# A graph attention layer's edge loop: scores in one PSUM bank, the freed bank used by DVE

## The chip, the cores and the metric

One Trainium2 chip, one core. The metric is the device time of one execution in microseconds. The engines are called PE (TensorE; its weight loads are PEld), DVE (VectorE), ACT (ScalarE), POOL (GpSimd) and SP (SyncE). SBUF is the working memory, PSUM the memory of eight banks, 2 KB per partition each, into which PE writes.

## The reference

A graph of 12500 nodes with 64 features and 212500 edges, sorted by target node; each node has a loop to itself. Two heads of width 64.

```python
h = relu(layernorm(x))                     # then, as "x", into one attention layer:
h1 = layernorm(h) * ln1_g + ln1_b
q, k, v = h1 @ Wq + bq, h1 @ Wk + bk, h1 @ Wv + bv
e = edge_attr @ We                         # 32 attributes per edge
alpha = sum(q[tgt] * (k[src] + e), -1) / 8
a = softmax of alpha over the edges of one target
agg = segment_sum(a * (v[src] + e), tgt)
out = agg @ Wp + bp + h
out = out + gelu(layernorm2(out) @ W1 + b1) @ W2 + b2
return x + out
```

## The kernel before

The edges are cut into tiles of 128 (an edge per partition) and the tiles into 52 chunks of K = 32. For every tile POOL gathers the 64 source features of its 128 edges with one indirect DMA (line 822) into `z`, whose other columns are the edge attributes, brought by SP, and a one. POOL issues 32 such gathers per chunk, one after another, and `z` has room for two chunks: group g (8 tiles) of chunk c may be gathered once PE has summed the same group of chunk c-2 (`tiles_summed`).

Since the edges are sorted by target, a tile touches few neighbouring nodes: a window of W = 32 nodes, one for each pair of tiles. A chunk has NB = 4 blocks of BT = 8 tiles. Which target an edge has within its window is written as a one-hot, `pick`: DVE compares the counting row `iota` (0 to 31, in SBUF, the same in all partitions) with the edge's offset (`rel` for the chunk that is scored, `rel_b` for the chunk that is summed), in `dve_pick` (line 660), 128x256 elements for a block.

Scores. PE multiplies the windows of the normalised nodes by `amat` (line 529), transposes `z` (line 543; ACT brings the result to `zT`, line 629), and multiplies both into a bank of `sc_ps` (line 561): for each edge the scores against all 32 targets of the window, for two heads, 512 columns for a block. `sc_ps` is banks 3 and 4, used in turn by b % 2; PE's wait at line 555 makes block b wait for DVE's reading of block b-2. DVE multiplies the bank by the one-hot into `prod` (line 697) and reduces it to `alpha` (line 701).

A scan over the chunk (`dve_scan`, lines 711 to 752, with small steps of PE between them) turns `alpha` into weights relative to the maximum; ACT takes the exponential, `wexp` (line 636).

Sums. They run one chunk behind the scores, in the same step. DVE makes the one-hot from `rel_b` (line 660) and multiplies it by `wexp` into `wmat` (line 678); PE multiplies `z` by `wmat` (line 572) into `ag_ps`; DVE adds that to the accumulator `acc` in SBUF (line 687).

The order on DVE within a step is written out in `dve_step`: weights of block 0; then for each block the weights of the next one, the scores of this one, and the additions of this one; then the scan. On PE (`pe_step`) it is, for each block, windows and transposes, sums, scores; then its part of the scan. Every engine's queue runs in this order, with semaphores between them.

There is a second version of the edge phase for windows of 128 nodes, without `span`; this graph takes the narrow one. Before the edge phase come the layer norms, the table for the gathers and the lists of indices; the gathers begin while other preparation is still going on. After it comes the node phase (from line 1081 on): projection, second layer norm, the two-layer network, and the output, in 25 groups.

Of the kernel before, what the change touches and what calls it, by code (L numbers as in the profile page):

```python
# [30 lines left out]
ALU = mybir.AluOpType  # L31
# [6 lines left out]
H = 2  # L38
Z = C + CE + 1
P = 128  # L40
# [24 lines left out]
def gnn_kernel(nc, x, src, dst, edge_attr, Wq, bq, Wk, bk, Wv, bv, We, Wp, bp,  # L65
               ln1_g, ln1_b, ln2_g, ln2_b, W1, b1, W2, b2, out):
    ctx = ExitStack()
    with ctx:
        ctx.enter_context(nc.allow_non_contiguous_dma(reason="weight vectors as columns, tile ends"))

        def sb(name, shape, dt=F32):
            return ctx.enter_context(nc.sbuf_tensor(name, shape, dt))

        def sem(name):
            return ctx.enter_context(nc.semaphore(name))
# [21 lines left out]
        at = 3 * NT * C  # L97
# [13 lines left out]
        iota = sb("iota", [P, WIDE])  # L111
# [37 lines left out]
        rel = sb("rel", [P, 2, K])  # L149
        rel_b = sb("rel_b", [P, K])  # L150
# [4 lines left out]
        prod = sb("prod", [P, 512])  # L155
        pick = sb("pick", [P, 256])
        wmat = sb("wmat", [P, 2, 512])
# [15 lines left out]
        banks = [ctx.enter_context(nc.psum_tensor(f"bank{i}", [P, 512], F32)) for i in range(8)]  # L173
        zt_ps, uw_ps, sc_ps, ag_ps, sn_ps = banks[0:2], banks[2], banks[3:5], banks[5:7], banks[7]
# [280 lines left out]
        attrs_in = [sem(f"attrs_in{i}") for i in range(2 * NG)]  # L455
        meta_in = [sem(f"meta_in{i}") for i in range(2)]
        z_ones = sem("z_ones")
        hn_t = sem("hn_t")
        hn_c = sem("hn_c")
        acc_zero = sem("acc_zero")  # L460
# [5 lines left out]
        sc_ready, sc_read, alpha_ready = sem("sc_ready"), sem("sc_read"), sem("alpha_ready")  # L466
        wmat_ready, tiles_summed, acc_added = sem("wmat_ready"), sem("tiles_summed"), sem("acc_added")
# [33 lines left out]
        def edge_phase(W, TB, span=None):  # L501

            BT = 256 // W
            NB = K // BT
            PB = BT // TB
            ZB = min(4, BT)
            HB = BT // ZB
            UN = H * (span or PB * W)

            def windows(eng, keys_ap, b, n=PB):  # L510

                first = 1 + 2 * b * BT
                _, v = nc.values_load_multi_w_load_instructions(
                    keys_ap[0:1, first:first + 2 * TB * (n - 1) + 1:2 * TB], engines=(eng,), min_val=0, max_val=N,
                    skip_runtime_bounds_check_because="dst is a node or the padding's node N")
                return v

            def offset(v, w):
                return nc.s_assert_within(v[w] - v[0], 0, span - W,
                                          skip_runtime_bounds_check_because="every pair of tiles fits a window on this path")  # L520
# [25 lines left out]
            def pe_scores_end(pe, c, par, half, b):  # L546
                cut = [uwin[:, w * H * W:(w + 1) * H * W] for w in range(PB)]
                if span:
                    v = windows(ENG.PE, keys[:, par, :], b)
                    cut = [uwin[:, 0:H * span].rearrange("z (h n) -> z h n", h=H)  # L550
                           [:, :, bass.ds(offset(v, w) if w else 0, W)]
                           for w in range(PB)]
                pe.wait_ge(uw_sb, c * NB + (b + 1))
                if not (isinstance(c, int) and c == 0 and b < 2):
                    pe.wait_ge(sc_read, c * NB + (b - 1))
                for j in range(HB):
                    pe.wait_ge(zt_sb, c * (NB * HB) + (b * HB + j + 1))
                    for i in range(ZB):
                        t = j * ZB + i
                        w = t // TB  # L560
                        last = nc.tensor.matmul(sc_ps[b % 2][:, t * H * W:(t + 1) * H * W],  # L561
                                                zT[:, b % 2, t * T:(t + 1) * T],
                                                cut[w], start=True, stop=True)
                last.then_inc(sc_ready, 1)
# [56 lines left out]
            def act_step(act, c, par, half):  # L621
                for b in range(NB):
                    act.wait_ge(uw_ready, c * NB + (b + 1))
                    if not (isinstance(c, int) and c == 0 and b == 0):
                        act.wait_ge(sc_ready, c * NB + b)
                    nc.scalar.activation(uwin[:, 0:UN], uw_ps[0:Z, 0:UN], ACT.Copy).then_inc(uw_sb, 1)  # L626
                    for j in range(HB):
# [27 lines left out]
                    ins.then_inc(dve_b, 1)  # L655
                    self.dve.wait_ge(dve_b, self.start + self.n)

            def dve_pick(own, offsets, b):

                own.link(nc.vector.tensor_tensor(  # L660
                    pick[:, :].rearrange("p (t w) -> p t w", w=W),
                    iota[:, 0:W].unsqueeze(1).broadcast_to([P, BT, W]),
                    offsets[:, b * BT:(b + 1) * BT].unsqueeze(2).broadcast_to([P, BT, W]), ALU.is_equal))

            def picked():
                return pick[:, :].rearrange("p (t w) -> p t w", w=W).unsqueeze(2).broadcast_to([P, BT, H, W])

            def four(ap):
                return ap.rearrange("p (t h w) -> p t h w", h=H, w=W)

            def dve_weights(dve, own, c, b):
                dve_pick(own, rel_b[:, :], b)
                if b == 0:
                    dve.wait_ge(wexp_ready, c + 1)
                if not (isinstance(c, int) and c == 0 and b < 2):
                    dve.wait_ge(tiles_summed, c * K + (b - 1) * BT)
                w = wexp[:, :, b * BT:(b + 1) * BT].rearrange("p h t -> p t h").unsqueeze(3).broadcast_to([P, BT, H, W])
                nc.vector.tensor_tensor(four(wmat[:, b % 2, :]), picked(), w, ALU.mult).then_inc(wmat_ready, 1)  # L678
                dve.wait_ge(wmat_ready, c * NB + (b + 1))

            def dve_add(dve, c, b, v):
# [8 lines left out]
            def dve_scores(dve, own, c, par, half, b):  # L690
                if b == 0:
                    dve.wait_ge(meta_in[par], half * 64 + 64)
                dve_pick(own, rel[:, par, :], b)
                dve.wait_ge(sc_ready, c * NB + (b + 1))
                if not (isinstance(c, int) and c == 0 and b == 0):
                    dve.wait_ge(alpha_ready, c * NB + b)
                nc.vector.tensor_tensor(four(prod[:, :]), four(sc_ps[b % 2][:, :]), picked(), ALU.mult).then_inc(sc_read, 1)  # L697
                dve.wait_ge(sc_read, c * NB + (b + 1))
                if b == 0 and not (isinstance(c, int) and c == 0):
                    dve.wait_ge(alphaT_ready, c)  # L700
                nc.vector.tensor_reduce(alpha[:, :, b * BT:(b + 1) * BT].rearrange("p h t -> p t h"),  # L701
                                        four(prod[:, :]), X_AXIS, ALU.add).then_inc(alpha_ready, 1)
# [52 lines left out]
            def dve_step(dve, c, par, half, sums=True):  # L755
                start = (c - 1) * per_step + (IN_SCORES + IN_SCAN) if sums else 0
                own = Own(dve, start)
                if sums:
                    dve_weights(dve, own, c - 1, 0)
                for b in range(NB):  # L760
                    if sums and b + 1 < NB:
                        dve_weights(dve, own, c - 1, b + 1)
                    if sums:
                        dve.wait_ge(scan_done, c)
                        nc.vector.memset(spare[:, :], 0.0)
                        v = windows(ENG.DVE, keys_b[:, :], b)
                    dve_scores(dve, own, c, par, half, b)
                    if sums:
                        dve_add(dve, c - 1, b, v)
                dve_scan(dve, own, c, par)  # L770
                assert own.n == (per_step if sums else IN_SCORES + IN_SCAN), own.n

            def vector(dve):
                dve_step(dve, 0, 0, 0, sums=False)
                over_chunks(dve, 1, lambda c, par, half: dve_step(dve, c, par, half), CHUNKS)
                own = Own(dve, (CHUNKS - 1) * per_step + IN_SCORES + IN_SCAN)
                dve_weights(dve, own, CHUNKS - 1, 0)
                for b in range(NB):
                    if b + 1 < NB:
                        dve_weights(dve, own, CHUNKS - 1, b + 1)  # L780
                    nc.vector.memset(spare[:, :], 0.0)
                    dve_add(dve, CHUNKS - 1, b, windows(ENG.DVE, keys_b[:, :], b))
                dve.wait_ge(acc_added, CHUNKS * NB * PB)

            return tensor, scalar, vector

        narrow_phase = edge_phase(NARROW, 2, SPAN)
        wide_phase = edge_phase(WIDE, 1)

        def either(engine, builder, which):  # L790
# [185 lines left out]
        at = [0]  # L976
# [287 lines left out]
```

## Time and profile before

| | |
|---|---|
| device time, median of 3 runs | 2490.54 us (2489.07 to 2493.11) |
| span of the profiled execution | 2489.1 us |
| POOL busy | 1715.3 us |
| PE busy | 1647.7 us |
| DVE busy | 1271.9 us |
| ACT busy | 509.9 us |
| mean granted TensorE clock | 0.651 of full speed |

The span runs from the first to the last instruction of the profiled execution. Busy time counts an engine's instructions and not the waiting between them. A row of a group of instructions has: line, engine, operation, what it writes and reads, shapes, count, then busy time, mean ns of one, and the engine's idle time just before them with what ended it. "issue" stands for idle time in which the engine waited for nothing that the profile shows.

### The profile page before, as it was taken

The page shows a single profiled execution, that of the slowest core. Times are in us where ns is not written, and L with a number is a line of the kernel's source. Part 1 is how long each engine was busy: PE and PEld are TensorE (multiplying, and loading weights), DVE is VectorE, ACT ScalarE, POOL GpSimd, SP SyncE. Part 2 cuts the span into 40 slices and gives each one's busy share as a digit, 9 for nine tenths or more (in the row PEclk, how much of TensorE's full clock was granted, in tenths as well). Part 3 has the DMA queues.
Part 4 walks back from the last instruction along what each step waited for, and adds up shares of the span by engine and source line. Part 5 has one row for each costly group of instructions (what it writes and reads, how often), then busy time and mean ns, then how long its engine had stood idle before and what let it go on. Part 6 is the DMA issues. An engine that isn't in the chain of part 4 may idle for free. (4 is left out here: it accounts for less than half of the span.)

```text
span 2489.1 us, 39552 instructions
## 1 busy us (share of the span) xinstructions
PE 1647.7 (66%) x10601; PEld 1498.1 (60%) x10601; DVE 1271.9 (51%) x3603; ACT 509.9 (20%) x947; POOL 1715.3 (69%) x1761
## 2 busy tenths in 40 slices
PE   1386767666675757566666666666666666656998
PEld 0285657666565656565656565656565666655776
DVE  5745544545454545454544444444545454545664
ACT  2421111111111111111111111111111111113564
POOL 3577777777777777777777777777777777751221
PEclk7656766666676767676767676766666666665555
DMA  5412222222222222222222222222222222210111
GB/s 150 123 32 40 44 38 42 40 40 40 40 40 39 42 37 42 38 42 38 42 39 41 38 42 38 42 41 41 39 42 38 42 40 40 40 24 28 45 45 40
DMA packets 313075, 110.25 MB, mean 44 GB/s; under 512 B 265082, under 2 KB 284662, under 8 KB 313042
## 3 DMA queue, kind: packets, MB, share of 16 engines
q0 software_dynamic: 53248, 54.63, 12.3%
q1 hardware_dynamic: 251492, 49.86, 10.4%
q10 hardware_dynamic: 8302, 5.36, 0.8%
q8 instruction: 16, 0.26, 0.0%
q14 instruction: 17, 0.14, 0.0%
HBM read 96.70 MB, written 13.01 MB: 44 GB/s over the span
## 5 line engine op out<-in xcount | busy, mean ns | idle before, releaser
L822 POOL DMA_INDIRECT z<-table,idx x1664 | 1626.7, 978 | 513.0 <-issue 503.8
L561 PE MATMUL bank<-uwin,zT 97*128 (+1 forms) x3328 | 501.7, 314 | 1.1
L543 PE MATMUL bank<-ident,z 128*97 128x128 f32 x1664 | 318.0, 353 | 267.7 <-DMA z<-table,idx 267.6
L561 PEld LDWEIGHTS bank<-uwin,zT 97*128 97x128 f32 x3328 | 479.5, 229 | 14.1 <-issue 5.2
L697 DVE TENSOR_TENSOR prod<-bank,pick 128x512 f32<-128x512 f32 x208 | 143.8, 691 | 651.6 <-PE bank L561 633.5
L543 PEld LDWEIGHTS bank<-ident,z 128*97 128x97 f32 x1664 | 279.3, 225 | 284.4 <-DMA z<-table,idx 284.4
L572 PEld LDWEIGHTS bank<-wmat,z 128*97 128x97 f32 x3328 | 423.2, 217 | 2.3 <-DVE wmat L678 2.2
L572 PE MATMUL bank<-wmat,z 128*97 128x64 f32 x3328 | 421.6, 296 | 1.8 <-DVE wmat L678 1.8
L629 ACT ACTIVATE zT<-bank 97x512 f32<-97x512 f32 x416 | 237.4, 595 | 373.8 <-PE bank L543 369.7
L687 DVE TENSOR_TENSOR acc<-acc,bank 97x64 f32 x832 | 182.2, 219 | 87.6 <-PE bank L572 2.8
L626 ACT ACTIVATE uwin<-bank 97x256 f32<-97x256 f32 x208 | 79.7, 383 | 623.3 <-PE bank L529 621.8
L529 PE MATMUL bank<-node_room,amat 65*97 x832 | 163.0, 328 | 34.8 <-issue 34.8
L660 DVE TENSOR_TENSOR pick<-iota,rel 128x256 f32<-128x256 f32 x208 | 88.8, 427 | 188.3 <-issue 188.3
L678 DVE TENSOR_TENSOR wmat<-pick,wexp 128x512 f32<-128x512 f32 x208 | 143.9, 692 | 15.4 <-ACT wexp L636 6.6
L701 DVE TENSOR_REDUCE alpha<-prod 128x16 f32<-128x512 f32 x208 | 143.1, 688 | 7.1
L529 PEld LDWEIGHTS bank<-node_room,amat 65*97 65x97 f32 x832 | 120.0, 197 | 44.2 <-issue 44.2
L632 ACT ACTIVATE fade<-drop 1x2 f32<-1x2 f32 x52 | 10.5, 203 | 623.8 <-DVE drop L732 623.8
L1108 POOL TENSOR_TENSOR z<-z,rows 125x256 f32<-125x256 f32 x25 | 18.2, 726 | 153.3 <-DMA z<-in_x 153.3
L1130 PEld LDWEIGHTS bank<-vmat,z 97*125 97x125 f32 x400 | 85.8, 329 | 46.9 <-issue 31.4
L586 PE MATMUL bank<-ident,top 64*1 64x64 f32 x52 | 13.6, 261 | 144.7 <-DVE top L718 144.7
L586 PEld LDWEIGHTS bank<-ident,top 64*1 64x1 f32 x52 | 4.0, 76 | 158.3 <-issue 158.3
L1130 PE MATMUL bank<-vmat,z 97*125 97x65 f32 x400 | 90.3, 419 | 13.3 <-ACT z L1081 13.3
(155 smaller groups left out, 1298.1 us busy)
## 6 DMA issues: line engine op xcount, KB each, us to landing
z<-table,idx POOLq DMA_INDIRECT x1664
z<-in_edge_attr SPq DMA_DIRECT2D x207, 128.0 KB, 2.4
acc<-in_x SPq DMA_DIRECT2D x4, 700.0 KB
h_rows<-acc SPq DMA_DIRECT2D x4, 700.0 KB
table<-acc SPq DMA_DIRECT2D x4, 700.0 KB
z<-h_rows SPq DMA_DIRECT2D x25, 112.0 KB
z<-in_x SPq DMA_DIRECT2D x25, 112.0 KB
out<-wmat SPq DMA_DIRECT2D x25, 112.0 KB
```

The lines of the kernel that those rows point to most:

```text
L529: last = nc.tensor.matmul(uw_ps[0:Z, (w * H + h) * width:(w * H + h + 1) * width], amat[:, h, :], hnT[:, bass.ds(first, width)], start=Tru ...
L543: last = nc.tensor.transpose(zt_ps[bank][0:Z, i * T:(i + 1) * T], z[:, k, :], ident[:, :])
L561: last = nc.tensor.matmul(sc_ps[b % 2][:, t * H * W:(t + 1) * H * W], zT[:, b % 2, t * T:(t + 1) * T], cut[w], start=True, stop=True)
L572: last = nc.tensor.matmul(ag_ps[b % 2][0:Z, w * H * W:(w + 1) * H * W], z[:, par * K + b * BT + t, :], wmat[:, b % 2, t * H * W:(t + 1) * ...
L629: nc.scalar.activation(zT[:, b % 2, j * ZB * T:(j + 1) * ZB * T], zt_ps[(b * HB + j) % 2][0:Z, 0:ZB * T], ACT.Copy).then_inc(zt_sb, 1)
L660: own.link(nc.vector.tensor_tensor(pick[:, :].rearrange("p (t w) -> p t w", w=W), iota[:, 0:W].unsqueeze(1).broadcast_to([P, BT, W]), offs ...
L678: nc.vector.tensor_tensor(four(wmat[:, b % 2, :]), picked(), w, ALU.mult).then_inc(wmat_ready, 1)
L687: nc.vector.tensor_tensor(a, a, ag_ps[b % 2][0:Z, w * H * W:(w + 1) * H * W] .rearrange("p (h w) -> p h w", h=H), ALU.add).then_inc(acc_ad ...
L697: nc.vector.tensor_tensor(four(prod[:, :]), four(sc_ps[b % 2][:, :]), picked(), ALU.mult).then_inc(sc_read, 1)
L701: nc.vector.tensor_reduce(alpha[:, :, b * BT:(b + 1) * BT].rearrange("p h t -> p t h"), four(prod[:, :]), X_AXIS, ALU.add).then_inc(alpha_ ...
L822: pool.indirect_dma_start(z[:, par * K + k, 0:C], None, table, bass.IndirectOffsetOnAxis(ap=idx[:, par, k:k + 1], axis=0))\
L1130: last = nc.tensor.matmul(banks[2 * s + h][0:NP, t * (C + 1):(t + 1) * (C + 1)], st[s][:, h, t, :], vmat[:, h, :], start=True, stop=True)
```

## The change

In the narrow version the scores use one bank only, bank 3 (`SB = 1`); PE's wait before the scores of block b is now for DVE's reading of block b-1. Bank 4 is then free. Its first 32 columns hold a copy of the counting row, made by DVE once ahead of its first step; its next 256 columns hold the one-hot for the weights. So the comparison that makes a one-hot reads the counting row from PSUM and the offsets from SBUF; the one-hot for the scores still goes to `pick` in SBUF, that for the weights goes to bank 4; and the product into `wmat` reads its one-hot from PSUM and `wexp` from SBUF. The scores' product reads the scores from PSUM and `pick` from SBUF, as before. The wide version is as it was.

```diff
@@ edge_phase
+            SB = 1 if span else 2
+            iota_at = banks[4][:, 0:W] if span else iota[:, 0:W]
+            pick_w = banks[4][:, W:W + BT * W] if span else pick[:, :]
@@ pe_scores_end
-                if not (isinstance(c, int) and c == 0 and b < 2):
-                    pe.wait_ge(sc_read, c * NB + (b - 1))
+                if not (isinstance(c, int) and c == 0 and b < SB):
+                    pe.wait_ge(sc_read, c * NB + (b - SB + 1))
...
-                        last = nc.tensor.matmul(sc_ps[b % 2][:, t * H * W:(t + 1) * H * W],
+                        last = nc.tensor.matmul(sc_ps[b % SB][:, t * H * W:(t + 1) * H * W],
@@ dve_pick, picked
-            def dve_pick(own, offsets, b):
+            def dve_pick(own, to, offsets, b):
                 own.link(nc.vector.tensor_tensor(
-                    pick[:, :].rearrange("p (t w) -> p t w", w=W),
-                    iota[:, 0:W].unsqueeze(1).broadcast_to([P, BT, W]),
+                    to.rearrange("p (t w) -> p t w", w=W),
+                    iota_at.unsqueeze(1).broadcast_to([P, BT, W]),
                     offsets[:, b * BT:(b + 1) * BT].unsqueeze(2).broadcast_to([P, BT, W]), ALU.is_equal))
-            def picked():
-                return pick[:, :].rearrange("p (t w) -> p t w", w=W).unsqueeze(2).broadcast_to([P, BT, H, W])
+            def picked(at):
+                return at.rearrange("p (t w) -> p t w", w=W).unsqueeze(2).broadcast_to([P, BT, H, W])
@@ dve_weights
-                dve_pick(own, rel_b[:, :], b)
+                dve_pick(own, pick_w, rel_b[:, :], b)
...
-                nc.vector.tensor_tensor(four(wmat[:, b % 2, :]), picked(), w, ALU.mult).then_inc(wmat_ready, 1)
+                nc.vector.tensor_tensor(four(wmat[:, b % 2, :]), picked(pick_w), w, ALU.mult).then_inc(wmat_ready, 1)
@@ dve_scores
-                dve_pick(own, rel[:, par, :], b)
+                dve_pick(own, pick[:, :], rel[:, par, :], b)
...
-                nc.vector.tensor_tensor(four(prod[:, :]), four(sc_ps[b % 2][:, :]), picked(), ALU.mult).then_inc(sc_read, 1)
+                nc.vector.tensor_tensor(four(prod[:, :]), four(sc_ps[b % SB][:, :]), picked(pick[:, :]), ALU.mult).then_inc(sc_read, 1)
@@ vector
+                if span:
+                    nc.vector.tensor_copy(iota_at, iota[:, 0:W]).then_inc(iota_ok, 1)
+                    dve.wait_ge(iota_ok, 1)
```

## Rows read from the trace of the kernel before

**Rows 1.** The page's first part: busy us (share of the span) and instructions.
```profile
PE 1647.7 (66%) x10601; PEld 1498.1 (60%) x10601; DVE 1271.9 (51%) x3603; ACT 509.9 (20%) x947; POOL 1715.3 (69%) x1761
```

**Rows 2.** Waits of POOL's gathers: us in total, times, longest us.
```profile
POOL z L822 <- issue: 503.8, 1653, 0.3
...
POOL z L822 <- DMA table<-acc: 6.2, 1, 6.2
POOL z L822 <- PE bank L572: 3.0, 10, 0.3
```

**Rows 3.** The gathers: ns min/median/max, first and last start; the page's group.
```profile
L822 POOL DMA_INDIRECT z<-table,idx x1664: 940/944/6018, 92.5 to 2225.0; - x185
...
L822 POOL DMA_INDIRECT z<-table,idx x1664 | 1626.7, 978 | 513.0 <-issue 503.8
```

**Rows 4.** Timeline of a middle chunk, POOL and DVE: start us, us, engine, line.
```profile
1024.38 0.69 DVE L697 TENSOR_TENSOR prod<-bank,pick 128x512 f32<-128x512 f32 x1 [3.15 <-PE bank L561]
...
1027.35 0.69 DVE L678 TENSOR_TENSOR wmat<-pick,wexp 128x512 f32<-128x512 f32 x1
1027.65 1.20 POOL L822 DMA_INDIRECT z<-table,idx  x1 [0.30 <-issue]
...
1029.09 0.42 DVE L660 TENSOR_TENSOR pick<-iota,rel 128x256 f32<-128x256 f32 x1 [0.94 <-issue]
1029.15 1.18 POOL L822 DMA_INDIRECT z<-table,idx  x1 [0.30 <-issue]
...
1029.70 0.69 DVE L697 TENSOR_TENSOR prod<-bank,pick 128x512 f32<-128x512 f32 x1 [0.19 <-DVE pick L660]
```

**Rows 5.** Timeline, gathers that begin inside lines 687 and 697.
```profile
1008.19 1.26 DVE L687 TENSOR_TENSOR acc<-acc,bank 97x64 f32 x4
...
1008.74 0.94 POOL L822 DMA_INDIRECT z<-table,idx  x1 [0.30 <-issue]
...
2211.90 0.69 DVE L697 TENSOR_TENSOR prod<-bank,pick 128x512 f32<-128x512 f32 x1 [3.39 <-PE bank L561]
...
2212.13 0.94 POOL L822 DMA_INDIRECT z<-table,idx  x1 [0.30 <-issue]
```

**Rows 6.** PE's waits for the gathers: all together, and one in the timeline.
```profile
PE bank L543 <- DMA z<-table,idx: 267.6, 75, 7.5
...
1039.74 2.02 PE L543 MATMUL bank<-ident,z 128*97 128x128 f32 x8 [5.54 <-DMA z<-table,idx]
```

**Rows 7.** Timeline, a gather that begins inside the scan of line 718.
```profile
1011.19 0.42 DVE L718 TENSOR_TENSOR_SCAN top<-keep,far 64x128 f32<-64x128 f32 x1
1011.28 1.08 POOL L822 DMA_INDIRECT z<-table,idx  x1 [0.30 <-issue]
```

**Rows 8.** Timeline of the preparation: three late gathers.
```profile
95.14 1.58 POOL L822 DMA_INDIRECT z<-table,idx  x1 [0.30 <-issue]
...
97.03 1.68 POOL L822 DMA_INDIRECT z<-table,idx  x1 [0.30 <-issue]
...
131.48 6.02 POOL L822 DMA_INDIRECT z<-table,idx  x1 [0.30 <-issue]
```

**Rows 9.** Timeline: PE's scores of two blocks, and DVE's product before the second.
```profile
1031.73 1.99 PE L561 MATMUL bank<-uwin,zT 97*128 97x64 f32 x16
...
185.94 0.69 DVE L697 TENSOR_TENSOR prod<-bank,pick 128x512 f32<-128x512 f32 x1
...
187.71 1.95 PE L561 MATMUL bank<-uwin,zT 97*128 97x64 f32 x16
```

**Rows 10.** DVE's groups by form: busy us, mean ns of one, idle before.
```profile
L678 DVE TENSOR_TENSOR wmat<-pick,wexp 128x512 f32<-128x512 f32 x208 | 143.9, 692 | 15.4 <-ACT wexp L636 6.6
L697 DVE TENSOR_TENSOR prod<-bank,pick 128x512 f32<-128x512 f32 x208 | 143.8, 691 | 651.6 <-PE bank L561 633.5 <-DVE pick L660 18.0
...
L660 DVE TENSOR_TENSOR pick<-iota,rel 128x256 f32<-128x256 f32 x208 | 88.8, 427 | 188.3 <-issue 188.3
L660 DVE TENSOR_TENSOR pick<-iota,rel_b 128x256 f32<-128x256 f32 x208 | 87.7, 422 | 15.6 <-DVE keys_b L752 12.9
```

More of the change, by code:

```diff
@@ L457, in gnn_kernel @@
         z_ones = sem("z_ones")
+        iota_ok = sem("iota_ok")
         hn_t = sem("hn_t")
```

## The prediction

> **What bounds the kernel now.** I read the busy table of the page first. POOL is busy for 69% of the span and PE for 66%, DVE for 51% [rows 1]; shares that close settle nothing, so I went on to what each engine waits for. In the list of waits POOL's gathers (line 822, 1664 of them) wait for the table at the start (6.2 us, once), then for "issue" 1653 times at 0.30 us, and for PE only ten times at 0.30 us, which is the same gap under another name [rows 2]. The timeline agrees: between any two of the 1664 gathers lies 0.30 to 0.32 us. So from the first at 92.5 us to the last at 2225.0 us [rows 3] POOL never stands still, and 86% of the span is a sum of 1664 gathers. PE does wait: for the gathers, 75 times, 267.6 us in all, and in a typical chunk of 32 tiles 5.54 us in one piece [rows 6]. Therefore the edge loop ends when POOL ends, and only what makes a gather shorter, or PE and DVE more than some 5 us per chunk longer, moves the time.
>
> Then I asked why the mean gather is 978 ns where the median is 944 [rows 3]. The timeline with POOL and DVE side by side answers it. A gather that begins while DVE is inside a weights' product (line 678) or a one-hot (line 660) is late by what is left of that operation, less about 0.12 us: at 1027.65 DVE is busy until 1028.04, and the gather takes 1.20; at 1029.15 DVE is busy until 1029.51, and it takes 1.18 [rows 4]. All of these read two SBUF tensors. A gather that begins inside the scores' product (line 697, PSUM and SBUF) or inside the accumulation (line 687, SBUF and PSUM) takes 0.94 [rows 5]. I put every gather to the DVE operation that runs 0.06 us after its start, and took its excess over 0.944:
>
> - in line 678: 95 gathers, 18.3 us of excess
> - in line 660 (both uses): 181 gathers, 27.2 us (16.1 for the scores' one-hot, 11.1 for the weights')
> - in line 718, the scan with two SBUF inputs: 44 gathers, 3.9 us, 88 ns each [rows 7]
> - in lines 697 and 687, one PSUM operand: 260 gathers, none late
> - in line 701, one input: 159 gathers, none late; beside an idle DVE: 665, none
>
> **The sum.** Excess over the median: 1626.7 - 1664 x 0.944 = 55.9 us [rows 3]. From it go 6.5 us of three gathers at the start, two beside long DVE operations of the preparation and one beside a memset (0.64 + 0.74 + 5.08) [rows 8], and line 718's 3.9 us. That leaves 45.5 us, the same as 18.3 + 27.2 counted one by one. The change gives each of the three operations one PSUM operand: the counting row for both one-hots, the weights' one-hot for the product. By the rows of 697 and 687, which have PSUM as the first and as the second input, such an operation delays no gather. So all 45.5 us go, and as POOL has no gaps they go from the end: the profiled execution would take 2489.1 - 45.5 = 2443.6 us of span, and since the median of the runs is 2490.54, 1.4 us over that span, the forecast is 2490.54 - 45.5 = 2445.0 us. Line 718 stays. It sits at a fixed distance behind the landing of a chunk's last gather, with none of the edited operations between the two on the path, so it should meet gathers in the same phase as now: 3.9 us again, with 0 and 52 x 0.3 = 15.6 us as its ends (0.3 us is the 0.42 us of the scan less 0.12).
>
> The Trainium skill (SBUF — State Buffer, section "Who interferes with whom") says that a DVE instruction with two SBUF inputs blocks a GpSimd instruction that reads SBUF but not one that only writes it, and infers that a tensor_tensor leaves descriptor generation alone. By that inference the gathers would not be late now and the change would give 0 us; the trace shows them late, so the first half holds here (a gather reads its indices, `idx`, from SBUF), and with it the sum stands.
>
> **One bank for the scores.** PE's scores of block b now wait until DVE has multiplied block b-1, not b-2. The distance is there already: block 1's product ends at 1030.39 and PE begins block 2's scores at 1031.73 [rows 4, 9]. The smallest distance of all 207 is 1.08 us, early in the run (DVE done at 186.63, PE's scores at 187.71) [rows 9]; block 3 has more, as it waits for its gathers anyway. Behind this wait on PE are the next window products and transposes, and behind those ACT's evictions. A DVE that is not slower triggers it never: 0 us. The bound from above is taken with the slower DVE of the last rival.
>
> **DVE's own durations.** A PSUM input costs nothing: 691 ns for line 697, 692 for line 678, same shape [rows 10]. A PSUM output, and reading and writing one bank in one operation, as the weights' one-hot now does, has no row. From below I take nothing, as rows 697 and 678 exclude a gain from the input's side; from above, that the two accesses take turns, so 256 elements cost twice: 692 - 422 = 270 ns more [rows 10], four times per chunk, 1.1 us. I take nothing, the nearer row being 697. The cover for 1.1 us is PE's wait of 5.54 us per chunk, shortened by the change to 5.54 - 0.88 = 4.7 us (45.5 / 52 = 0.88); without cover it would be 52 x 1.1 = 56 us. In the last chunk, after the last gather, nothing covers it: 0 to 1.1 us. The copy of the counting row is one DVE operation ahead of the first step, of 128x32 elements and so below the 0.42 us of a 128x256 one-hot [rows 10]; POOL waits for nobody there either [rows 2]: 0 us, and 0.4 at the most. The node phase behind the gathers is untouched.
>
> **The rivals.**
>
> Part of it only. The weights' one-hot writes PSUM, which no row shows; if that still holds gathers up, its 11.1 us stay: 2456.1. If the one-hots still do altogether, 27.2 stay: 2472.2. Against: which side an operand is on made no difference in 260 gathers. Together 7%.
>
> Nothing. If what delays a gather is DVE's activity of some kinds and not the count of its SBUF operands, as the skill's inference about descriptor generation would have it, the time stays at 2490.5. Against: 697 and 678 are the same operation with the same shape and length, and differ in one operand's memory alone. 3%.
>
> The ordering shifts. Gathers become evenly spaced, and the scan of line 718 or other two-operand pieces meet them in a worse phase: up to 15.6 - 3.9 = 11.7 us back, 2456.7; or they miss it altogether, 2441.1. 5% beyond the forecast's neighbourhood.
>
> Slower. The edited DVE operations become longer in PSUM, and with one bank for scores PE cannot run ahead of them, so DVE's block time is the chunk's time. Place: blocks 0 to 2 of a chunk, where DVE already needs 5.32 us per block (1024.38 to 1029.70) [rows 4]. It decides from g > 5.54 / 4 = 1.4 us of growth per block, as four blocks must eat all that PE waits. The three edited operations take 0.427 + 0.422 + 0.692 = 1.54 us, so they must nearly double. If they double outright, 4 x 1.54 = 6.2, less the 4.7 of cover, is 1.5 us per chunk x 52 = 78 us: 2523. For it speaks that no row shows a PSUM output; against it that only one of the three writes there. 3%.
>
> **How the numbers follow.** Forecast 82%, 2445.0. Range: from 2439 (line 718's 3.9 us gone as well, 2 us of scatter as among the runs of before) to 2458 (the weights' one-hot or the scan's worse phase, plus scatter); it leaves out the one-hots altogether, nothing, and slower, some 9% with what is unforeseen, and I do not narrow it. What a measurement of this kernel can tell from no change is about 0.2%, 5 us. Faster takes in the forecast, the partial cases and the shift: 94%. Same: 3%. Slower: 3%.
>
> **What would show it.** Right: mean gather near 951 ns, sum near 1581 us; gathers that begin inside the one-hots and products take 0.94; the gap stays 0.30; 32 gathers take 40.0 us instead of 40.9; PE's wait for the gathers per chunk falls to about 4.7 us. Line 718's gathers still take 1.08. The distance from the scores' product to the next block's scores stays over 1 us, and PE shows no wait for DVE there. Wrong: gathers of 1.2 us inside line 660 or 678; durations over 0.43 and 0.70 us in those lines; POOL waiting for PE; or the saved time returning as gaps between gathers, which the counting above assumes constant.

## The result

The changed kernel takes 2438.89 us (median of 4 runs, 2437.46 to 2439.57), the one before 2491.82 (4 runs): a ratio of 0.9785, with an interval of 0.9771 to 0.9798. It is faster, as forecast, and by more: 52.9 us between the medians against 45.5. The range, 2439.0 to 2458.0, missed the time by 0.1 us, which is less than the 2 us between single runs of one kernel; the 7 us between forecast and time are not scatter.

The page of the kernel after (busy us and share; then the group of the gathers), to stand beside [rows 1, 3]:

```profile
PE 1655.1 (68%) x10601; PEld 1506.3 (62%) x10601; DVE 1277.8 (52%) x3604; ACT 511.4 (21%) x947; POOL 1662.9 (68%) x1761
...
L829 POOL DMA_INDIRECT z<-table,idx x1664 | 1574.0, 946 | 512.2 <-issue 505.3
```

The gathers' sum fell from 1626.7 to 1574.0 us, by 52.7, and the span from 2489.1 to 2437.8, by 51.3; what lies behind the gathers moved by 1.5 us only (from the last gather's end to the end of the span it is 264.6 us, before 263.1). POOL has no gap but the 0.30 us between gathers, as in [rows 2]. One gather is here one indirect DMA's row on POOL; it is late by what it takes over 0.94 us. The timeline after, gathers that begin inside the product and inside both one-hots:

```profile
524.35 0.69 DVE L682 TENSOR_TENSOR wmat<-bank,wexp 128x512 f32<-128x512 f32 x1
524.38 0.94 POOL L829 DMA_INDIRECT z<-table,idx  x1 [0.30 <-issue]
...
535.56 0.42 DVE L664 TENSOR_TENSOR pick<-bank,rel 128x256 f32<-128x256 f32 x1 [0.84 <-issue]
535.61 0.94 POOL L829 DMA_INDIRECT z<-table,idx  x1 [0.30 <-issue]
...
553.08 0.43 DVE L664 TENSOR_TENSOR bank<-bank,rel_b 128x256 f32<-128x256 f32 x1
553.09 0.94 POOL L829 DMA_INDIRECT z<-table,idx  x1 [0.30 <-issue]
```

These are the situations of [rows 4], where a gather took 1.18 and 1.20 us; each now takes 0.94. Over the trace 218 gathers begin inside the three edited operations, and none is late. DVE's groups, to stand beside [rows 10], show what the operands in PSUM cost DVE (busy us, mean ns):

```profile
L682 DVE TENSOR_TENSOR wmat<-bank,wexp 128x512 f32<-128x512 f32 x208 | 143.8, 691 | 14.8 <-ACT wexp L640 5.3
L664 DVE TENSOR_TENSOR bank<-bank,rel_b 128x256 f32<-128x256 f32 x208 | 89.1, 429 | 15.5 <-DVE keys_b L756 12.9
L664 DVE TENSOR_TENSOR pick<-bank,rel 128x256 f32<-128x256 f32 x208 | 88.2, 424 | 188.4 <-issue 188.4
```

7 ns more for the one-hot that reads and writes one bank (429 against 422), where the bound was 270.

Where, then, do the 7 us beyond the forecast come from? I put each gather to its DVE operation again. The edited operations account for the 45.5. The gathers beside the backward scan (line 718, now 722) lost 2.5 us: 3.9 before, 1.3 after. A gather in the preparation grew by 0.8. And the gather of 6.02 us beside the last memset [rows 8] is gone: 5.1 us. 45.5 + 2.5 - 0.8 + 5.1 = 52.3, of 52.7.

```profile
132.62 5.39 DVE L978 MEMSET acc<- 97x6400 f32 x1 [1.40 <-issue]
133.37 0.94 POOL L829 DMA_INDIRECT z<-table,idx  x1 [0.30 <-issue]
...
137.92 0.18 DVE L779 COPY bank<-iota 128x32 f32<-128x32 f32 x1
138.13 0.42 DVE L664 TENSOR_TENSOR pick<-bank,rel 128x256 f32<-128x256 f32 x1
```

The memset is as long as before, and a gather beside it takes 0.94. What has changed is what follows the memset in DVE's queue: before, the first one-hot with two SBUF inputs, now the copy of the counting row. In the trace of before that one-hot began at 136.32 and took 0.36, so it ended at 136.68; 136.68 - 131.48 - 0.12 = 5.08 us, which is the lateness of that gather to the hundredth, by the rule that fitted the gathers beside the one-hots and the weights' product:

```profile
131.01 5.39 DVE L971 MEMSET acc<- 97x6400 f32 x1 [1.40 <-issue]
136.32 0.36 DVE L660 TENSOR_TENSOR pick<-iota,rel 128x256 f32<-128x256 f32 x1
```

That is a theory with a number: the queued operation, the next one in DVE's queue, already keeps the gather out while the memset before it still runs.

### The profile page after: what moved, and what is told of

It is laid out like the page before. It is cut to its first block and busy times, and to the rows that moved or that the text cites. A ratio compares the mean times of both kernels' runs of the same rounds, so it can differ in the third digit from the quotient of the medians.

```text
span 2437.8 us, 39554 instructions
## 1 busy us (share of the span) xinstructions
PE 1655.1 (68%) x10601; PEld 1506.3 (62%) x10601; DVE 1277.8 (52%) x3604; ACT 511.4 (21%) x947; POOL 1662.9 (68%) x1761
## 5 line engine op out<-in xcount | busy, mean ns | idle before, releaser
L829 POOL DMA_INDIRECT z<-table,idx x1664 | 1574.0, 946 | 512.2 <-issue 505.3
L565 PE MATMUL bank<-uwin,zT 97*128 (+1 forms) x3328 | 491.1, 309 | 0.8
L565 PEld LDWEIGHTS bank<-uwin,zT 97*128 97x128 f32 x3328 | 469.8, 225 | 11.7 <-issue 4.1
L547 PE MATMUL bank<-ident,z 128*97 128x128 f32 x1664 | 323.4, 357 | 204.4 <-DMA z<-table,idx 204.2
L576 PEld LDWEIGHTS bank<-wmat,z 128*97 128x97 f32 x3328 | 432.1, 221 | 2.3 <-DVE wmat L682 2.2
L576 PE MATMUL bank<-wmat,z 128*97 128x64 f32 x3328 | 429.3, 300 | 1.8 <-DVE wmat L682 1.8
L533 PE MATMUL bank<-node_room,amat 65*97 x832 | 170.8, 339 | 35.0 <-issue 35.0
L664 DVE TENSOR_TENSOR pick<-bank,rel 128x256 f32<-128x256 f32 x208 | 88.2, 424 | 188.4 <-issue 188.4
L533 PEld LDWEIGHTS bank<-node_room,amat 65*97 65x97 f32 x832 | 126.3, 206 | 44.3 <-issue 44.3
L682 DVE TENSOR_TENSOR wmat<-bank,wexp 128x512 f32<-128x512 f32 x208 | 143.8, 691 | 14.8 <-ACT wexp L640 5.3
```

Source lines behind the costliest of these rows:

```text
L533: last = nc.tensor.matmul(uw_ps[0:Z, (w * H + h) * width:(w * H + h + 1) * width], amat[:, h, :], hnT[:, bass.ds(first, width)], start=Tru ...
L547: last = nc.tensor.transpose(zt_ps[bank][0:Z, i * T:(i + 1) * T], z[:, k, :], ident[:, :])
L565: last = nc.tensor.matmul(sc_ps[b % SB][:, t * H * W:(t + 1) * H * W], zT[:, b % 2, t * T:(t + 1) * T], cut[w], start=True, stop=True)
L576: last = nc.tensor.matmul(ag_ps[b % 2][0:Z, w * H * W:(w + 1) * H * W], z[:, par * K + b * BT + t, :], wmat[:, b % 2, t * H * W:(t + 1) * ...
L664: own.link(nc.vector.tensor_tensor(to.rearrange("p (t w) -> p t w", w=W), iota_at.unsqueeze(1).broadcast_to([P, BT, W]), offsets[:, b * BT ...
L682: nc.vector.tensor_tensor(four(wmat[:, b % 2, :]), picked(pick_w), w, ALU.mult).then_inc(wmat_ready, 1)
```

## The experiments

**One part at a time.** Four kernels on one chip, with 21 runs of the kernel before at 2492.45 us. The first has the one bank alone:

```diff
-            iota_at = banks[4][:, 0:W] if span else iota[:, 0:W]
-            pick_w = banks[4][:, W:W + BT * W] if span else pick[:, :]
+            iota_at = iota[:, 0:W]
+            pick_w = pick[:, :]
```
(and without the copy of the counting row.)

> One part alone: the scores in one bank, every DVE operation with its operands as before. Theory A (a gather is late only when DVE holds a two-SBUF-input operation, running or next in its queue): the time of before within 0.2%, gathers late inside the one-hots and the weights' product as before, 45 us in all; and one gather of about 6 us beside the last memset, because the first one-hot, with two SBUF inputs, is queued right behind that memset. Rival B (the 6 us gather was chance): that gather takes 0.94. Rival C (one bank costs something that was hidden by faster gathers): slower by over 0.2%.

2492.82 us, ratio 1.0004 (0.9994 to 1.0013). The gathers sum to 1627.5 us, and beside the memset one takes 6.34 us. The one bank alone does nothing, and rival B falls here: the long gather is back, late by 5.40; the one-hot ended at 138.14, the gather began at 132.61, which gives 5.41.

The second has the counting row in PSUM and leaves the weights' one-hot in SBUF (`pick_w = pick[:, :]`).

> The counting row in PSUM, the weights' one-hot still written to SBUF (so the product into wmat has two SBUF inputs). Theory A: the gathers are never late inside the one-hots (27.2 us go) nor beside the last memset (5.1 us go), and are late inside the weights' product by about 18 us: 2490.5 - 32.3, about 2458 us. Rival (an operation's length or activity delays gathers): about 2490 us. If each part's share depends on the phase that the other sets, the product's lateness differs from 18 us by more than 5.

2459.17 us, ratio 0.9876 (0.9860 to 0.9891): 33.3 us, where 32.3 were expected. Inside the one-hots no gather of 152 is late. Inside the product they still are, 17.9 us in all:

```profile
526.06 0.69 DVE L682 TENSOR_TENSOR wmat<-pick,wexp 128x512 f32<-128x512 f32 x1
526.27 1.30 POOL L829 DMA_INDIRECT z<-table,idx  x1 [0.30 <-issue]
```

The third has the weights' one-hot in PSUM and the counting row in SBUF (`iota_at = iota[:, 0:W]`, without the copy).

> The weights' one-hot in PSUM, the counting row still read from SBUF: only the product into wmat gets a PSUM input. Theory A: 18.3 us go, the one-hots stay late (27.2 us) and so does the gather beside the last memset (6 us): about 2472 us. The weights' one-hot is also written to PSUM here without reading from the same bank: if its 422 ns differ from those of the full change, reading and writing one bank has a price.

2456.12 us, ratio 0.9856 (0.9841 to 0.9871): 36.3 us, twice the 18.3 expected, and a miss. The one-hots, which I had left at 27.2 us, cost 11.3 here: 2.3 in place of 16.1 for the scores', 9.1 in place of 11.1 for the weights'. The two timelines tell why. In [rows 4] the product delays the gather of 1027.65; the next gather therefore begins at 1029.15, 0.06 us into the scores' one-hot, and is delayed as well. In this kernel, at the same place of the sequence:

```profile
1017.39 0.94 POOL L826 DMA_INDIRECT z<-table,idx  x1 [0.30 <-issue]
1017.42 0.69 DVE L682 TENSOR_TENSOR wmat<-bank,wexp 128x512 f32<-128x512 f32 x1
1018.64 0.95 POOL L826 DMA_INDIRECT z<-table,idx  x1 [0.30 <-issue]
1019.16 0.42 DVE L664 TENSOR_TENSOR pick<-iota,rel 128x256 f32<-128x256 f32 x1 [0.93 <-issue]
1019.89 0.95 POOL L826 DMA_INDIRECT z<-table,idx  x1 [0.30 <-issue]
```

The product delays nobody, and the one-hot falls between two gathers. In the trace of before, 71 gathers were late by over 0.05 us in the product, and after 46 of them the next one was late in the scores' one-hot (of 78 such in all); here 17 are late there. A gather that is released at an operation's end is put in step with DVE, and meets its next operation at a fixed place. So the parts' gains do not add: 33.3 and 36.3 alone, 53 together. That the one-hot's output in PSUM changes nothing is seen here too, as with two SBUF inputs it still delays:

```profile
534.84 0.43 DVE L664 TENSOR_TENSOR bank<-iota,rel_b 128x256 f32<-128x256 f32 x1
534.94 1.13 POOL L826 DMA_INDIRECT z<-table,idx  x1 [0.30 <-issue]
```

The one-hot takes 430 ns in this kernel without a read from its bank, 429 with it in the full change: reading and writing one bank has no price, a PSUM output has 7 ns. Of the three kernels of this group, the two whose first one-hot has two SBUF inputs show the long gather beside the memset (6.34 and 6.71 us), the third does not.

The fourth leaves the kernel before as it is, but for a copy:

```diff
+                if span:
+                    nc.vector.tensor_copy(prod[:, 0:W], iota[:, 0:W]).then_inc(iota_ok, 1)
+                    dve.wait_ge(iota_ok, 1)
                 dve_step(dve, 0, 0, 0, sums=False)
```

> The kernel before with one copy of 128x32 (one SBUF input, into SBUF) and a wait for it put between the last memset and the first one-hot, nothing else. Theory A (the queued one-hot takes the port while the memset still runs): the 6.0 us gather falls to at most 1.3 us, and the time by about 5 us, to 2485.5, 0.2%. Rival B (chance): the time of before, and the gather is as likely long as in before.

2485.90 us, ratio 0.9980 (0.9971 to 0.9989): 6.5 us from one copy that nobody reads, and its wait. All gathers beside the memset take 0.94 us. The term I had called untouched is 5 us of the change, made by where its copy stands. This kernel adds two things at once, a small operation directly behind the memset and a wait ahead of the one-hot; which of them frees the gather was not taken apart.

**What must be queued.** Six kernels put an operation with two SBUF inputs between memset and copy in the full change. The edit of the first of them; in the other five the added operation differs, or has a wait ahead of it:

```diff
                 if span:
+                    nc.vector.tensor_tensor(prod[:, 0:W], iota[:, 0:W], iota[:, W:2 * W], ALU.add).then_inc(iota_ok, 1)
+                    dve.wait_ge(iota_ok, 1)
                     nc.vector.tensor_copy(iota_at, iota[:, 0:W]).then_inc(iota_ok, 1)
```

> The full change with one addition of 128x32 that reads two SBUF inputs (the counting row's two quarters) put right behind the last memset, ahead of the copy of the counting row. Theory A (a two-SBUF-input operation that is queued behind a running one already keeps the port from the gathers): one gather of about 6 us comes back beside the memset, late by the addition's end less the gather's start less 0.12 us, and the time is 5 us (0.2%) over the full change's 2438.9, about 2444. Rival B (only running operations block): that gather is late by at most 0.3 us and the time stays at 2439.

2440.04 us, ratio 0.9792 (0.9779 to 0.9806), and no long gather: a miss for the theory as it stood. The timeline:

```profile
130.66 5.39 DVE L980 MEMSET acc<- 97x6400 f32 x1 [1.40 <-issue]
131.15 0.94 POOL L831 DMA_INDIRECT z<-table,idx  x1 [0.30 <-issue]
...
135.97 0.13 DVE L779 TENSOR_TENSOR prod<-iota 128x32 f32<-128x32 f32 x1
```

The addition has two SBUF inputs and follows the memset without a wait, and no gather was kept out. It differs from the kernel's own one-hot in size, in broadcast and in the wait for the offsets. I took these apart one by one. Each of the next five kernels was run once, and the 3 runs of the kernel before on one of these chips lie 2.9 us apart, so what counts in them is the trace and not the time. With the one-hot's own size, shape and wait:

> The full change with a one-hot of 128x256 with both inputs in SBUF, broadcast as the first one-hot of the kernel before, and with its wait for the offsets' load, right behind the last memset. As the small addition there brought no 6 us gather back, theory A needs what the two differ in: size, shape and the wait. Theory A1 (the queued operation keeps the port, if it is like the kernel's own): one gather late by the one-hot's end less its own start less 0.12 us, 5 to 6 us. Rival (something else in the kernels without the copy makes it): no gather late by over 0.3 us there.

One gather of 6.86 us, late by 5.92 (139.31 - 133.27 - 0.12 = 5.92). The time was 2448.26 us in its one run.

> The same, without the wait and with both inputs from the counting row. If size or broadcast shape decides: a gather late by 5 to 6 us. If the wait ahead of it decides: none.

Late by 5.40 (136.61 - 131.09 - 0.12 = 5.40), 2444.56 us. The wait is not needed.

```profile
130.94 5.39 DVE L983 MEMSET acc<- 97x6400 f32 x1 [1.40 <-issue]
131.09 6.34 POOL L834 DMA_INDIRECT z<-table,idx  x1 [0.30 <-issue]
136.25 0.36 DVE L780 TENSOR_TENSOR prod<-iota 128x256 f32<-128x256 f32 x1
```

> The small two-input operation of 128x32 without broadcast, now with the wait for the offsets' load ahead of it. If the wait decides: a gather late by 5 to 6 us. If size or shape decides: none.

No late gather, 2439.98 us. The wait does not make one either.

> The full change with a comparison of 128x128 behind the last memset, both inputs in SBUF, in plain rows without broadcast. If size decides: a gather late by its end less the gather's start less 0.12 us, 5 to 6 us, unless the border lies above 128 elements. If the broadcast shape decides: no late gather there.

Late by 6.27 - 0.94 = 5.33, where the rule gives 137.93 - 132.47 - 0.12 = 5.34; 2446.47 us:

```profile
132.39 5.39 DVE L982 MEMSET acc<- 97x6400 f32 x1 [1.40 <-issue]
132.47 6.27 POOL L833 DMA_INDIRECT z<-table,idx  x1 [0.31 <-issue]
137.70 0.23 DVE L779 TENSOR_TENSOR prod<-iota,ident 128x128 f32<-128x128 f32 x1
```

> The full change with a comparison of 128x32 behind the last memset, both inputs broadcast from 4 and 8 columns. If size decides: no late gather, as with the plain one of this size. If the broadcast shape decides: a gather late by 5 to 6 us.

No late gather, 2440.58 us. So it is the size: 128 and 256 elements per partition keep gathers out while still queued, in plain rows as in broadcast, 32 do not, in either. The border between 32 and 128 was not measured, and size and duration (0.13 us against 0.23 and 0.36) go together here. As the copy in copy_first has 32 elements too, it does not show that a one-input operation is free of this.

**How far this reaches.** All of this is behind one memset of 5.39 us. The traces have other places where an operation with two SBUF inputs follows another without a wait, and they limit the finding. In the first chunk the scores' one-hot of 128x256 stands without a wait behind the reduction of 0.69 us. In long_two_banks and long_one_bank (below), three gathers began inside that reduction, 0.55 to 0.60 us ahead of the one-hot, and none was late:

```profile
149.02 0.69 DVE L711 TENSOR_REDUCE alpha<-prod 128x16 f32<-128x512 f32 x1
149.02 0.94 POOL L832 DMA_INDIRECT z<-table,idx  x1 [0.30 <-issue]
149.62 0.41 DVE L666 TENSOR_TENSOR pick<-iota,rel 128x256 f32<-128x256 f32 x1
```

And in the kernel before the weights' one-hot stands without a wait behind the last of four additions. The 23 gathers that began in that addition 0.02 to 0.05 us ahead of the one-hot were late by 0.31 to 0.34. In this kernel, one_bank, onehot_only and copy_first, 20 gathers began further ahead, 0.05 to 0.20 us, while additions ran, and none was late. One of the 23:

```profile
907.87 1.27 DVE L687 TENSOR_TENSOR acc<-acc,bank 97x64 f32 x4
909.00 1.28 POOL L822 DMA_INDIRECT z<-table,idx  x1 [0.30 <-issue]
909.05 0.42 DVE L660 TENSOR_TENSOR pick<-iota,rel_b 128x256 f32<-128x256 f32 x1
```

So the block 5 us ahead of the operation was seen behind the memset alone; in the loop it is 0.05 us at most, and these may as well be the gather's own way to its first read. What makes the memset different, its length or its kind, stays open.

**Operands or activity.** The full change with 208 more products on DVE, once with both inputs in SBUF and once with the counting row in PSUM:

```diff
                 dve_pick(own, pick[:, :], rel[:, par, :], b)
+                own.link(nc.vector.tensor_tensor(
+                    extra[:, :].rearrange("p (t w) -> p t w", w=W), iota[:, 0:W].unsqueeze(1).broadcast_to([P, BT, W]),
+                    pick[:, :].rearrange("p (t w) -> p t w", w=W), ALU.mult))
```
(the twin has `iota_at` in place of `iota[:, 0:W]`.)

> The full change plus, behind each scores' one-hot, one product of 128x256 into a scratch tile, with both inputs in SBUF (208 of them, about 0.42 us each). Theory A: gathers that begin inside it are late. With a blocked share of 0.30 us in a gather's cycle of 1.25 us, chance phases would give 208 x 0.24 x 0.15 = 7.5 us; locked phases anything up to 208 x 0.3 = 62 us. Expected 7 to 40 us over its twin with a PSUM input. Rival (activity of DVE as such): the same time as the twin.

> The twin of the other: the same extra product, the same shape and place, but its first input is the counting row in PSUM. Theory A: DVE is busy 88 us longer and no gather is late: the full change's 2438.9 within 0.2%. Rival: DVE's extra activity delays gathers, as much as in the twin.

2446.26 us (2444.43 to 2447.45) against 2440.24 us (2439.72 to 2440.73): 6.0 us, under the 7 to 40 expected and near the 7.5 that chance phases would give. The first row pair below is the kernel with SBUF inputs, the second its twin:

```profile
730.35 0.43 DVE L699 TENSOR_TENSOR extra<-iota,pick 128x256 f32<-128x256 f32 x1
730.43 1.16 POOL L833 DMA_INDIRECT z<-table,idx  x1 [0.30 <-issue]
```

```profile
795.08 0.42 DVE L699 TENSOR_TENSOR extra<-bank,pick 128x256 f32<-128x256 f32 x1
795.12 0.95 POOL L833 DMA_INDIRECT z<-table,idx  x1 [0.30 <-issue]
```

Of the 59 gathers that begin inside the first kind the lateness sums to 5.7 us; of 72 inside the second, to nothing. DVE does the same work for the same time in both, so the rival that activity delays gathers falls. The twin's 88 us of DVE work cost 1.4 us against the full change, measured on another chip, which the intervals do not tell from nothing.

**The scan too.**

```diff
+                fwd = banks[4][0:R, W + BT * W:W + BT * W + T] if span else far[:, :]
-                own.link(nc.vector.tensor_tensor_scan(far[:, :], keep[:, 0:T], sn_ps[0:R, 0:T], -BIG, ALU.min, ALU.max))
-                nc.vector.tensor_tensor_scan(top[:, T - 1::-1], keep[:, T:0:-1], far[:, T - 1::-1], -BIG, ALU.min, ALU.max)\
+                own.link(nc.vector.tensor_tensor_scan(fwd, keep[:, 0:T], sn_ps[0:R, 0:T], -BIG, ALU.min, ALU.max))
+                nc.vector.tensor_tensor_scan(top[:, T - 1::-1], keep[:, T:0:-1], fwd[:, ::-1], -BIG, ALU.min, ALU.max)\
```

> The full change, and the forward scan's result too is written to bank 4, so that the backward scan has one PSUM input; it is the last two-input operation of the loop beside which gathers were late (13 of them, 1.3 us). Theory A: none is late there any more; mean gather at 0.945 us or below, the time 1 to 4 us under the full change, which is too little to be told by the clock alone. Rival: lateness moves to the other small two-input operations of the scan.

2436.74 us, ratio 0.9777 (0.9764 to 0.9790), gathers 1573.1 us, mean 945 ns. None is late beside the backward scan any more, but the theory's "none is late there" holds for that line alone. Beside the three small operations of lines 715, 716 and 741, twelve gathers are late by 0.03 to 0.11 us, 0.7 us in all; in the full change five were, 0.2 us in all. So part of the 1.3 us came back there, as the rival had it:

```profile
1024.42 0.28 DVE L715 TENSOR_TENSOR keep<-drow 64x127 f32<-64x127 f32 x1 [0.16 <-issue]
1024.47 1.06 POOL L830 DMA_INDIRECT z<-table,idx  x1 [0.30 <-issue]
```

It is the fastest kernel of the study, by 2 us, which its interval does not tell from the full change's.

**One bank when DVE is the bound.** Three more reductions of the scores' product per block, in the kernel before and in the one with one bank:

```diff
+                for r_ in range(3 if span else 0):
+                    nc.vector.tensor_reduce(extra[:, 16 * r_:16 * r_ + 16], prod[:, :].rearrange("p (n w) -> p n w", w=32), X_AXIS, ALU.add).then_inc(extra_ok, 1)
+                if span:
+                    dve.wait_ge(extra_ok, 3 * (c * NB + (b + 1)))
```

> The kernel before with three more reductions of 128x512 per block behind the scores' product (one input, 0.69 us each, results not used): 2.1 us per block, 8.3 per chunk. By the prediction's model the chunk without POOL is 40.9 - 5.5 = 35.4 us; with 8.3 more it is 43.7, over the 40.9 of the gathers: about 2490 + 51 x 2.8 = 2630 us, with POOL waiting for PE. If the slack was larger than the model has it, less, down to 2490.

> The same three reductions with the scores in one bank. If the one bank costs nothing even with DVE as the bound (PE has the reductions, the additions and the next one-hots to redo the bank in): the time of its two-bank twin within 0.3%. Rival: PE's scores come too late for DVE's next product, 1 to 3% slower than the twin.

2585.28 us with two banks, 2585.60 with one (2 runs each): the same. With one bank the new wait is there, in the list of waits (us in total, times, longest), and it costs nothing. The likely reason, not taken apart, is that DVE still has reductions, additions and the next one-hots to do while PE refills the bank:

```profile
POOL z L832 <- PE bank L578: 106.3, 72, 3.4
...
PE bank L567 <- DVE prod L703: 43.5, 50, 0.9
```

The 2585 stand against 2630 expected. POOL now waits for PE, as the model has it once the slack is used up, but a chunk takes 42.5 us, not 43.7: by that model the slack was some 1.2 us larger than read from PE's one wait. POOL's waits for PE are 106.3 us here and 111.6 in the twin with two banks.

## Why the prediction was right in its mechanism and short in its size

**What bounds the kernel**: right. The gathers' sum and the span moved together, by 52.7 and 51.3 us.

**The 45.5 us of the three operations**: right. None of the gathers inside them is late, and the twins show that it is the second SBUF input. One count behind it was loose: of the 260 gathers put to lines 697 and 687, 224 begin inside one of these operations, and the others in the pauses between the additions; none is late in either.

The Trainium skill (SBUF — State Buffer, section "Who interferes with whom") was weighed in the prediction. Its statement that a second SBUF input blocks a GpSimd instruction that reads SBUF holds: 5.7 us of lateness against none between the twins. Its inference that a tensor_tensor leaves descriptor generation alone does not hold for these gathers.

**"From it go 6.5 us of three gathers at the start"**: this step failed, and it is the mis-sized term. The forecast put the 5.08 us of the 6.02 us gather down to the memset it ran beside, and so outside the change. It belonged to the one-hot queued behind the memset. One_bank and onehot_only bring it back, copy_first alone takes it away. The trace of before could have told it: 12 gathers beside the two other memsets took 0.94 us, and the lateness fits the one-hot's end by the rule already found. Why the queued one-hot blocks so early behind this memset is open. With this term the sum is 50.6 us and the forecast 2439.9.

**"Line 718 stays"**: short by 2.5 us, within its own ends of 0 and 15.6. 27 gathers meet it in place of 44. In the other kernels with all three operations in PSUM it cost 1.2 to 3.0 us. Why the phase moved was not settled; the argument that nothing edited lies on the path to it was only an argument, and wrong in its result. The price of one was misread as well: in [rows 7] the scan ends 0.33 us behind the gather's start and the gather is late by 0.14, so beside this line it is the rest of the operation less 0.19 us, not 0.12. The upper end of 15.6 us was too high for that reason: 52 x 0.23 = 12.

**The one-hot in PSUM, the copy, the one bank**: nothing, as forecast. The distance between a block's product and the next block's scores was to stay over 1 us. In one place of the early run it is 0.36:

```profile
183.93 0.69 DVE L701 TENSOR_TENSOR prod<-bank,pick 128x512 f32<-128x512 f32 x1
...
184.98 1.95 PE L565 MATMUL bank<-uwin,zT 97*128 97x64 f32 x16
```

No wait is listed there, and all others are at 1.04 or more.

**What would show it**: gathers of 946 ns were seen for 951, a chunk of 32 gathers in 39.98 us on average behind the preparation for 40.0 (before 40.92). PE's waits for gathers were to fall by 0.88 us a chunk; they fell from 267.6 to 204.2 us, 1.2 a chunk.

**The rivals**: "part of it only" priced the one-hots' 27.2 us as a block that stays whole, 2472.2. The kernel built like that took 2456.1, because the lateness of one operation feeds that of the next.

**The range** failed at its low end by 0.1 us. It took in line 718's 3.9 us and 2 us of scatter, and had no place for the start's 6.5, which were subtracted as certain.

## What to carry to other kernels

Where GpSimd issues indirect DMAs back to back, compare the mean duration of one with its median, and put each late one to the DVE operation at its start; if these have two SBUF inputs, one input in PSUM frees them; here it did not lengthen the DVE operation (691 ns for 692, 424 for 427). It is worth time only where the chain of gathers is the bound, as here. Count every late one, those in the preparation too, and before calling one foreign to the change look also at what is queued behind the operation it ran beside; here that mattered behind a long memset. Gains of this kind do not add, since each late issue sets the phase of the next.

## What the runs showed of the hardware

- A gather that begins while DVE works on two SBUF inputs is late by that operation's end less its own start less 0.12 us (less 0.19 for the scan of line 718). One PSUM input, as the first or the second, makes it nothing; a PSUM output with two SBUF inputs does not (1.13 us for 0.94). Two SBUF tensors are not the only case: beside the one-input tensor_scalar of line 716 in the kernel after, two gathers were late by 0.04 and 0.05 us. The 159 beside the one-input reduction were not.
- The block can begin before the operation runs: a two-SBUF-input operation of 128x128 or 128x256 that was queued behind a 5.39 us memset kept a gather out for 5.1 to 6.1 us, in eight kernels out of eight that had one there (before, one_bank, onehot_only, long_two_banks and long_one_bank, first_big_wait, first_big, first_128_plain). In onehot_only the gather began at 133.12 and the memset at 133.35 by the profile, so by these starts the block was there before the memset ran. When exactly it is taken was not measured. Operations of 128x32 did not do it, in three of three, nor did a one-input copy of that size. Behind shorter operations in the loop it reached back by 0.05 us at most (23 gathers in the kernel before), and three gathers that began inside a 0.69 us reduction with such an operation queued behind it were not late.
- In the Trainium skill (SBUF — State Buffer, section "SBUF: two separate sides") the pair of ports is held for the whole instruction by whichever starts first. For a running DVE operation the traces agree (1.30 us for a gather 0.48 us ahead of a product's end). For a gather that started first they show no such hold: in the kernel before the weights' product began while a gather ran in 155 of 208 cases and took 0.69 us in these as in the others. For a queued DVE operation behind the memset the hold was 5 us longer than the instruction, which itself took 0.23 to 0.36.
- One DVE operation that reads and writes the same PSUM bank took 429 ns for 128x256; writing PSUM and reading SBUF took 430.
